# The second pass in pieces of 2048 pixels instead of 1024, with loads and stores of one pair of images and one softmax per 2048 pixels

### What does this kernel compute?

```python
def cosine_attention(x):                       # B, C, H, W
    f = x.reshape(B, C, H * W)
    colsum = f.sum(axis=2)
    score = einsum('bcn,bc->bn', f, colsum)
    norm = maximum(linalg.norm(score, axis=1, keepdims=True), EPS)
    return (score / norm).reshape(B, H, W)

v = group_norm(x, G=32)                        # per image, two channels in a group
s = cosine_attention(v)
y = einsum('bchw,oc->bohw', v, pw_w) + pw_b
s_ = cosine_attention(y)
raise_sp = softmax(s_ - s, axis=0)             # over the 16 images, at each pixel
att_score = sigmoid(s_ * (1.0 + raise_sp))[:, None]
out = x + y * att_score
```

### What does the change do?

A piece of the second pass is 2048 pixels instead of 1024 and `piece_x` has two slots instead of four, of the same size together; three of the eight pairs use an additional slot in `tiles_in`. A load or a store moves one pair of a piece (128 rows in runs of 8 KB) instead of two pairs (runs of 4 KB), 1 MB as before, and each pair's load has a semaphore of its own. A piece has 16 steps of 1024 pixels. At a step the gate is spread by two matmuls of 512 columns instead of four of 256. The scores of the piece that follows are summed one pair after each of the steps 2 to 9 (four matmuls of 512 columns), and the one softmax per 2048 pixels follows in steps 10 to 15. VectorE adds x to a pair's 2048 pixels in one instruction, after the gate multiplies of both steps. Several intermediate results of the softmax now share one buffer (`weighed`), and the first 4096 pixels are two pieces.

```diff
-    PIECE = 1024
+    PIECE = 2048
+    STEP = 1024
+    STEPS = PIECE // STEP
     PART = PIECE // QUADS
     PIECES = N // PIECE
-    SLOTS = 4
+    SLOTS = 2
+    PER = SLOTS * PAIRS * STEPS
     RESIDENT = SLOTS * PIECE
     GRAM_PX = N - RESIDENT
     TILES_PER = GRAM_PX // TILE_PX
...
-    SCORES_AFTER = {0: range(0, 4), 1: range(4, 8)}
-    ROWS_AFTER, EXP_AFTER, TANH_AFTER = 1, 4, 6
-    TURN_AFTER, SOFTMAX_AFTER, GATE_AFTER = 1, 3, 5
+    assert EXTRA_PAIRS < PAIRS
+    SCORES_AFTER = {2 + p: p for p in range(PAIRS)}
+    ROWS_AFTER, EXP_AFTER, TANH_AFTER = 10, 13, 15
+    TURN_AFTER, SOFTMAX_AFTER, GATE_AFTER = 10, 12, 14
...
+        scores = gatweighed([PB, 2 * B])
+        weighed = gatweighed([PB, B])
+        z_sb = gatweighed([PB])
+        rz_sb = gatweighed([PB])
+        gate_parts = gatweighed([PB, B]).rearrange("q i r -> q (i r)").bitcast(F16).rearrange(
             "q (i r) -> q i r", i=PB)
-        gate_rows = gate_sb([2, PB * B]).rearrange("q k r -> q (k r)").bitcast(F16).rearrange(
+        gate_rows = gatweighed([2, PB * B]).rearrange("q k r -> q (k r)").bitcast(F16).rearrange(
...
+        def x_of(i, u, p):
+            slot = x_slot(i, u, p)
+            return extra_x[:, p, :] if slot is None else piece_x[:, slot, p, :]
...
-                        pairs = slice(g * STORE_PAIRS, (g + 1) * STORE_PAIRS)
-                        sp.dma_start(out_rows[:, pairs, bass.ds(i * (SLOTS * PIECE) + u * PIECE, PIECE)],
-                                     x_of(i, u, pairs)).then_inc(group_stored[u][g], DMA)
+                    for p in range(PAIRS):
+                        at_least(sp, added, i * (SLOTS * PAIRS) + (u * PAIRS + p + 1))
+                        sp.dma_start(out_rows[:, p, bass.ds(i * (SLOTS * PIECE) + u * PIECE, PIECE)],
+                                     x_of(i, u, p)).then_inc(pair_stored[u][p], DMA)
...
+            def load_pair(i, u, p):
                 first = i * (SLOTS * PIECE) + u * PIECE
-                pool.dma_start(x_of(i, u, pairs),
-                               x_rows[:, pairs, bass.ds(first, PIECE)]).then_inc(piece_loaded[u % SLOTS], DMA)
+                pool.dma_start(x_of(i, u, p), x_rows[:, p, bass.ds(first, PIECE)]).then_inc(
+                    pair_loaded[u % SLOTS][p], DMA)
...
+                        pool.wait_ge(pair_stored[stored_u][p], i * DMA + (0 if of_before else DMA))
+                        if first and stored_u + following == 2 * SLOTS and p < EXTRA_PAIRS:
+                            pool.wait_ge(pair_loaded[0][p], DMA)
+                        load_pair(i, stored_u - (SLOTS if of_before else 0) + following, p)
...
-            def resident_scores(r, when):
...
+            def resident_scores(r, first, end):
                 for p in range(first, end):
                     for j in range(QUADS):
                         nc.tensor.matmul(resident_ps[r][j * QUAD:(j + 1) * QUAD, :],
                                          score_w[:, p * 2 * B:(p + 1) * 2 * B],
                                          piece_x[:, r, p, j * PART:(j + 1) * PART],
                                          start=False, stop=False, skip_group_check=True)
-                if end == PAIRS and r % 2 == 1:
-                    open_or_close(resident_banks[r // 2], False).then_inc(scores_summed, 2)
+                if end == PAIRS:
+                    open_or_close(resident_ps[r], False).then_inc(scores_summed, 1)
...
-            def conv(i, u, p):
-                n = u * PAIRS + p
+            def conv(i, u, p, v):
+                n = (u * PAIRS + p) * STEPS + v
                 for k in range(HALVES):
-                    at_least(pe, y_ready, i * (SLOTS * PAIRS * HALVES) + (n - 1) * HALVES + k + 1)
-                    nc.tensor.matmul(y_ps[k], conv_w[:, p, :], x_of(i, u, p)[:, k * BANK:(k + 1) * BANK],
+                    at_least(pe, y_ready, i * (PER * HALVES) + (n - 1) * HALVES + k + 1)
+                    first = v * STEP + k * BANK
+                    nc.tensor.matmul(y_ps[k], conv_w[:, p, :], x_of(i, u, p)[:, first:first + BANK],
                                      start=True, stop=True).then_inc(conv_done, 1)
-            def sum_scores(i, u, pairs):
-                if pairs[0] == 0:
-                    at_least(pe, piece_loaded[u % SLOTS], i * (STORES * DMA) + STORES * DMA * (u // SLOTS))
+            def sum_scores(i, u, p):
+                at_least(pe, pair_loaded[u % SLOTS][p], i * DMA + DMA * (u // SLOTS))
+                if p == 0:
                     at_least(pe, rows_ready, i * SLOTS + u)
-                for p in pairs:
-                    for j in range(QUADS):
-                        last = nc.tensor.matmul(scores_ps[j * QUAD:(j + 1) * QUAD, :],
-                                                score_w[:, p * 2 * B:(p + 1) * 2 * B],
-                                                x_of(i, u, p)[:, j * PART:(j + 1) * PART],
-                                                start=(p == 0), stop=(p == PAIRS - 1))
-                if pairs[-1] == PAIRS - 1:
+                for j in range(QUADS):
+                    last = nc.tensor.matmul(scores_ps[j * QUAD:(j + 1) * QUAD, :],
+                                            score_w[:, p * 2 * B:(p + 1) * 2 * B],
+                                            x_of(i, u, p)[:, j * PART:(j + 1) * PART],
+                                            start=(p == 0), stop=(p == PAIRS - 1))
+                if p == PAIRS - 1:
...
             def pieces(i, last_pieces):
                 for u in range(SLOTS):
-                    for p in range(PAIRS):
-                        n = u * PAIRS + p
+                    for t in range(PAIRS * STEPS):
+                        p, v = t // STEPS, t % STEPS
+                        n = u * PAIRS * STEPS + t
                         if not (isinstance(i, int) and i == 0 and n < EARLY_Y):
-                            conv(i, u, p)
-                        if p == 0:
+                            conv(i, u, p, v)
+                        if t == 0:
                             at_least(pe, gate_ready, i * SLOTS + u + 1)
-                        at_least(pe, gated, i * (SLOTS * PAIRS) + n - 1)
-                        for j in range(QUADS):
-                            last = nc.tensor.matmul(gate_ps[n % 2][:, j * PART:(j + 1) * PART], select[:, j, p, :],
+                        at_least(pe, gated, i * PER + n - 1)
+                        for k in range(HALVES):
+                            last = nc.tensor.matmul(gate_ps[n % 2][:, k * PART:(k + 1) * PART],
+                                                    select[:, v * HALVES + k, p, :],
                                                     gate_rows[:, u % 2, :], start=True, stop=True)
                         last.then_inc(gate_spread, 1)
                         resident = isinstance(i, int) and i == 0 and u + 1 < SLOTS
...
-                at_least(act, scores_turned, n)
+                at_least(act, gate_ready, n)
                 nc.scalar.activation(score_rows[:, :], scores_from, ACT.Identity, bias=row_b[:, 0:1],
                                      scale=row_inv[:, 0:1]).then_inc(rows_ready, 1)
...
             def exponentials(n):
                 at_least(act, scores_ready, n + 1)
-                nc.scalar.activation(e_sb[:, :, :], diff_sb[:, :, :], ACT.Exp).then_inc(exp_ready, 1)
+                nc.scalar.activation(weighed[:, :, :], weighed[:, :, :], ACT.Exp).then_inc(exp_ready, 1)
...
-                nc.scalar.activation(tanh_sb[:, :, :], g_sb[:, :, :], ACT.Tanh, scale=0.5).then_inc(tanh_ready, 1)
+                nc.scalar.activation(weighed[:, :, :], weighed[:, :, :], ACT.Tanh, scale=0.5).then_inc(tanh_ready, 1)
                 at_least(act, tanh_ready, n + 1)
...
                         if not (isinstance(i, int) and i == 0 and n < EARLY_Y):
-                            at_least(act, added, i * (SLOTS * PAIRS) + n + 1 - Y_SLOTS)
+                            at_least(act, added, i * (SLOTS * PAIRS) + (n - Y_SLOTS) // STEPS + 1)
                             for k in range(HALVES):
-                                y_out(i, n, p, k)
-                        if more and p == ROWS_AFTER:
+                                y_out(i, n, t // STEPS, k)
+                        if more and t == ROWS_AFTER:
                             score_rows_out(following)
-                        if more and p == EXP_AFTER:
+                        if more and t == EXP_AFTER:
                             exponentials(following)
-                        if more and p == TANH_AFTER:
+                        if more and t == TANH_AFTER:
                             gate_out(following)
...
-                        at_least(dve, y_ready, i * (SLOTS * PAIRS * HALVES) + (n + 1) * HALVES)
-                        at_least(dve, gate_spread, i * (SLOTS * PAIRS) + n + 1)
+                    def gate(t):
+                        n = u * PAIRS * STEPS + t
```

(119 more changed lines are left out.)

52 lines of the change are left out of this document (16 added, 36 removed).

### What did one profiled run look like?

The page is one execution under the profiler, slowest core; times in us unless marked ns, Lnnn a source line. Parts: engine busy times, 40 slices in busy tenths (PEclk is TensorE's granted clock), DMA queues, the critical chain, the costliest instruction groups (busy, mean ns, idle before and its releaser), DMA issues.

```text
span 2141.1 us, 58208 instructions
## 1 busy us (share of the span) xinstructions
PE 1917.8 (90%) x23632; PEld 1164.3 (54%) x23632; DVE 1892.7 (88%) x1920; ACT 875.2 (41%) x1467; POOL 612.7 (29%) x725
## 2 busy tenths in 40 slices
PE   5877777877777889999999999999999999999997
PEld 5776766767677544444444444444444444444443
DVE  5877877878778599999999999999999999999998
ACT  0110101101102265555555555555555555555554
POOL 4765666666666111111111111111111111111100
PEclk9999999999999999999999999999999999999999
DMA  9999999999999389899999999999999999999985
GB/s 323 399 395 372 391 384 389 388 391 393 393 406 356 150 308 389 326 383 387 381 388 384 386 385 381 389 380 387 385 388 384 388 382 386 390 382 384 392 333 216
DMA packets 209270, 791.94 MB, mean 370 GB/s; under 512 B 16384, under 2 KB 16384, under 8 KB 209024
## 3 DMA queue, kind: packets, MB, share of 16 engines
q0 software_dynamic: 133248, 499.17, 62.7%
q1 hardware_dynamic: 75904, 290.97, 34.0%
HBM read 521.63 MB, written 268.44 MB: 369 GB/s over the span
## 4 chain that ended last, share of the span: by engine, by line
PE 45%; DVE 21%; DMA 15%; issue 10%; POOL 5%; ACT 2%; DVEq 1%; SPq 0%
PE banks L569 25%; PE banks L582 10%; DMA tiles_in<-in_x,run_of_row 10%; DVE turned_or_y L973 7%; PE banks L601 7%; DVE turned_or_y L759 6%; DVE piece_x L979 5%; DMA turned_or_y<-in_x,run_of_row 4%; POOL tiles_in L364 3%; PE banks L425 2%; ACT turned_or_y L710 2%; POOL turned_or_y L364 1%; DVE turned_or_y L957 1%; DMA turned_or_y<-in_x 1%; DVE turned_or_y L950 1%
## 5 line engine op out<-in xcount | busy, mean ns | idle before, releaser
L569 PE MATMUL banks<-piece_x,conv_w 128*128 128x512 f32 x2024 | 966.1, 600 | 0.0
L710 ACT ACTIVATE turned_or_y<-banks,conv_b 128x512 f32<-128x512 f32 x1024 | 703.5, 687 | 503.0 <-PE banks L569 489.9
L425 PE MATMUL banks<-turned_or_y 128*64 128x65 f32 x15360 | 524.8, 229 | 182.2 <-DVE turned_or_y L759 142.5
L973 DVE TENSOR_TENSOR turned_or_y<-turned_or_y,banks 128x1024 f32<-128x1024 f32 x512 | 613.6, 1208 | 54.7 <-ACT turned_or_y L710 53.8
L979 DVE TENSOR_TENSOR piece_x<-turned_or_y,piece_x 128x1024 f32<-128x1024 f32 x506 | 609.5, 1215 | 0.0
L425 PEld LDWEIGHTS banks<-turned_or_y 128*64 128x64 f32 x15360 | 492.8, 143 | 214.1 <-DVE turned_or_y L759 159.4
L759 DVE STREAM_TRANSPOSE turned_or_y<-tiles_in 128x2048 f32<-128x2048 f32 x180 | 415.1, 2308 | 123.1 <-DMA tiles_in<-in_x,run_of_row 60.2
L569 PEld LDWEIGHTS banks<-piece_x,conv_w 128*128 128x128 f32 x2024 | 343.6, 190 | 298.3 <-issue 176.2
L376 POOL DMA_DIRECT2D piece_x<-in_x x237 | 166.4, 702 | 1185.2 <-DMA out<-piece_x 1152.7
L364 POOL DMA_INDIRECT tiles_in<-in_x,run_of_row x354 | 331.8, 937 | 202.4 <-DVE turned_or_y L759 136.4
L601 PEld LDWEIGHTS banks<-turned_or_y,grams_or_select 128*128 128x128 f16 x2048 | 194.3, 98 | 348.7 <-issue 251.0
(11 more groups left out here) (106 smaller groups left out, 278.0 us busy)
## 6 DMA issues: line engine op xcount, KB each, us to landing
out<-piece_x SPq DMA_DIRECT2D x253, 1024.0 KB, 9.0
piece_x<-in_x POOLq DMA_DIRECT2D x237, 1024.0 KB, 9.7
piece_x<-in_x SPq DMA_DIRECT2D x8, 2048.0 KB
tiles_in<-in_x,run_of_row POOLq DMA_INDIRECT x354
tiles_in<-in_x SPq DMA_DIRECT2D x12, 256.0 KB, 5.8
tiles_in<-in_x POOLq DMA_DIRECT2D x3, 1024.0 KB, 7.4
out<-tiles_in SPq DMA_DIRECT2D x3, 1024.0 KB, 8.9
turned_or_y<-in_x,run_of_row POOLq DMA_INDIRECT x118
```

What stands on the lines that cost most here:

```text
L425: done = nc.tensor.matmul(gram_ps[h][d * C:(d + 1) * C, :], block[:, 0:C], block, start=first and j == 0, stop=last and j == BLOCKS // 2 - ...
L569: nc.tensor.matmul(y_ps[k], conv_w[:, p, :], x_of(i, u, p)[:, k * BANK:(k + 1) * BANK], start=True, stop=True).then_inc(conv_done, 1)
L710: nc.scalar.activation(y_sb[:, n % Y_SLOTS, k * BANK:(k + 1) * BANK], y_ps[k], ACT.Identity, bias=conv_b[:, p:p + 1], scale=1.0).then_inc( ...
L973: tt(y_sb[:, n % Y_SLOTS, :], y_sb[:, n % Y_SLOTS, :], gate_ps[n % 2], ALU.mult).then_inc(gated, 1)
```

### How fast was the old version?

| | |
|---|---|
| time, median of 3 runs | 2144.66 us (2144.64 to 2147.21) |
| profiled execution: its time, its span | 2142.82 us, 2141.1 us |
| busy in the span: TensorE, VectorE, ScalarE, GpSimd | 90%, 88%, 41%, 29% |
| first pass and small steps | about 0 to 780 us |
| second pass | about 780 us to the end |
| DMA in the stretch from 1200 to 2000 us | 385 GB/s, 307.62 MB in 79796 packets |
| store of a group of two pairs (1024 KB), issue to landing, same stretch | 9.2 us, median of 147 |
| load of a group of two pairs (1024 KB), issue to landing, same stretch | 9.8 us, median of 147 |
| VectorE's nine small operations of the softmax and gate, same stretch | 100.5 us together, 36 or 37 of each |

### Faster or slower?

The kernel now needs 5.6% more time.

The changed kernel takes 2268.18 us (median; 2266.82 to 2271.45), the kernel before beside it 2145.93 us: 5.6% slower, ratio 1.0564 with a 95% interval of 1.0534 to 1.0593. The profiled execution has a span of 2267.7 us.

The account below looks back on a forecast made before the run. TensorE was taken as the limit of the second pass. +2.4 us per 2048 pixels x 30 = +72 us, less some 12 us at the first and last piece, gave +60 us: 2204 us, 2145 to 2235 eight times in ten.

Parts of the forecast that it names:

- Batches of scores: Second pass, TensorE: eight score batches per 2048 pixels instead of four, about 0.34 us each beside streaming; +1.0 to +1.4 us.
- The wait for VectorE: Gate spreads 10 to 18: TensorE stands about 2 us per 2048 pixels instead of 0.5, waiting for VectorE; +1.5 us.
- Work taken off VectorE: Second pass: merging adds and softmaxes, about 0.17 us fixed in each instruction, should save about 2 us per 2048 pixels.
- The deduction at the ends: First and last piece, which have no scores beside them: some 12 us off the +72 us.
- Loads: Second pass: 28 us from a pair's add to its next use, against 9.2 + 9.8 us for landings; no wait.
- The way to the other side: Score batches overlap, so the extra 0.34 us vanishes, and 8 KB runs relieve full DMA engines: near 2120 us; faster 0.18.

### Why the direction of the prediction was right and its size too small

The forecast was 2204 us, slower by 60, with an upper bound of 2235; the kernel took 2268, slower by 122. Of the 62 us between them, about 25 are a lower clock that the forecast did not have, 18 a wait of TensorE that it made too short, 10 the batches of scores and 9 a deduction at the ends.

**The main cause.** TensorE and VectorE were nearly matched in the kernel before (395 and 380 us busy in 400). The change takes only 0.7 us per 2048 pixels off VectorE, and puts all the scores, which are TensorE's work alone, into steps 2 to 9 of a piece of 16 steps and the whole softmax, most of it VectorE's, into steps 10 to 15. VectorE idles in the first part (busy for 20.63 us of 26.74) and is late in the second (14.80 of 15.08), and TensorE, which can be only two steps ahead, waits 2.6 us in each piece of 2048 pixels instead of 0.5. Behind this wait its clock falls, and the scores in eight batches instead of four cost a fixed amount more often. Of 4.16 us more per 2048 pixels the wait has 2.1, the batches 1.2 and the clock 0.85; in 30 pieces 125 us. With the scores summed in batches of two pairs, the gate one step earlier and three softmax operations left out on VectorE, all together, the changed kernel took 2163.5 us where the effects measured one by one add up to 2164. That the wait is VectorE's work, and that the clock and the batches cost about what is said, is shown by runs; that the order of scores and softmax puts VectorE behind is read from the trace, as no run laid them side by side again, and none split the merged add (2.29 us) to see its share.

**Batches of scores: right, but entered too small.** Eight batches of scores per 2048 pixels instead of four were forecast to cost 1.0 to 1.4 us, from 0.34 us that a batch takes beside the streaming of its columns. The trace after has 0.99 us for a pair and 0.19 more for the next convolution, +1.24 in all against four batches of 2.05. With two pairs in a batch (1.85 and 0.19 us) the kernel took 2224.2 us, 44 less. The Trainium skill, "TensorEngine Tiling (Array Packing)", Key Properties, says that changing the tiling mode drains the engine. Scores use four column groups and the matmuls around them the whole array, and the trace agrees in that 0.3 us are lost for each batch, with one pair or two; that the drain is what takes them was not tested by itself. In the sum, however, the forecast used 0.9 for this term (2.4 in all beside 1.5 for the wait), less than its own bounds: 10 us lost in adding up.

**The wait for VectorE: right in kind, too small, and at another place.** The forecast weighed TensorE's work from the gate spread of step 10 to that of step 2 of the next piece (17.3 us) against VectorE's in the same steps (19 us), and got a wait of 2 us, less the 0.5 of before, at the end of these steps, for the gate buffers. Measured are 2.6 us in front of the spread of step 0, for the transpose that completes the gate: +2.1 instead of +1.5, 18 us in 30 pieces. VectorE's work was sized well: from the gate multiply of step 10 (at 1538.97) to the end of that of step 0 (1557.96) it takes 19.0 us. But the forecast let both engines start together, and VectorE starts 0.97 us after the start of TensorE's spread of step 10 (1538.00), as the spread must end first and VectorE is still at the double add of the pair before (1536.76 to 1539.05). That VectorE's work is behind the wait and not the latency of the chain is shown by the run with softmax and gate one step earlier: the wait split in two, 0.85 us at step 14 and 1.50 at step 0, both for gate multiplies, and a piece took the same 46.91 us that it takes at full clock. With the sum, reciprocal and multiply of the softmax left out, 1.2 us of VectorE's work, the piece took 1.19 us less.

**Work taken off VectorE: too large.** Merging adds and softmaxes was to save VectorE about 2 us per 2048 pixels. By its busy time it saved 0.7 (41.4 to 40.7 us). No term of the sum was this saving.

**TensorE's clock: missed.** The forecast took each matmul at its old duration and gave the clock no term. After the wait of 2.6 us the granted clock was 0.59 over 4.2 us in the stretch looked at, the lower level of 1.2 GHz for most of it, and a convolution took 3.29 us instead of 1.72; 11 of 17 waits were followed by that, 0.85 us per 2048 pixels on the mean. In the second pass of the kernel before the longest wait of TensorE was 1.1 us and, from 1200 to 2000 us, the clock stood at 1.00. With matmuls that nobody needs in this wait the kernel took 2247.7 us, and with the wait split in two 2242.2, both with the clock at 1.00: 20 and 26 us of the 122. The Trainium skill, "TensorE: Matmul & The Clock Gate", Loop structure matters more than you think, says that a loop with a long wait for a DMA between its matmuls brings the engine back to the lower clock, and that one with matmuls back to back keeps the higher. The trace agrees in part: here the wait is one for VectorE, and 6 of the 17 left the clock where it was.

**The deduction at the ends: too large.** The forecast took 12 us off for the first and the last piece, which have no scores beside them. 30 x 4.16 = 125 us against 122 measured leave 3 for them.

**Loads: right.** No wait for a load was expected with two slots, and none appears, not even at 379 GB/s with a piece in 44.26 us. The way to the other side, DMA engines that had held the kernel back and are relieved by runs of 8 KB, did not come about: with every transfer cut into runs of 4 KB the changed kernel took 2267.6 us, the same. The DMA engines of the changed kernel are not full (0.94), so this run says nothing of full ones. For the kernel before (share 1.01) the answer rests on its trace: the only wait of TensorE there from 1200 to 2000 us is the one for VectorE, 9.2 us in all.

### What carries over to other kernels?

Where two engines are nearly matched, a sum over a whole period does not tell the time: lay out the steps in which one engine has the extra work and those in which the other has it, and compare the lag that builds up with the buffers between them. One long wait of TensorE (2.6 us here) can cost more than two short ones of nearly the same sum (0.85 and 1.50), since the clock may fall behind it; moving a dependent step by one place took off 26 us here. Small matmuls on column groups belong in few, long batches, and longer DMA runs are worth nothing where transfers are not waited for.

### What had not been expected of the hardware

A wait of 2.5 to 2.6 us was followed by a lower granted clock of TensorE in about two of three cases (11 of 17), and it then cost some 1.5 us (a piece of 48.41 us instead of 46.91). Two waits of 0.85 and 1.50 us, 6.0 us apart, did not lower it, nor did one of 1.4 us a piece in the run without three softmax operations. Why the other six waits of the same length left it alone was not settled.
